# A graph-attention stack in four layers: row weights laid into PSUM through DRAM, and layer 0's sums turned back by transposes

### What is the reference?

```python
def gat(h, adj, a_src, a_dst, slope):            # layer 0: h = x, slope 0.01
    e = leaky_relu((h @ a_src)[:, None] + (h @ a_dst)[None, :], slope)
    att = softmax(where(adj > 0, e, NEG), axis=1)
    return att @ h
x = layernorm(x + gat(x, adj, a0))                      # layer 0, no linear map
x = layernorm(x + gat(x @ W1 + b1, adj, a1, slope=1))   # layer 1, no leaky relu
x = layernorm(x + gat(x @ W2 + b2, adj, a2, 0.2))       # layer 2
x = layernorm(x + elu(gat(x @ W3, adj, a3, 0.2)))       # layer 3
```

### What was edited?

Only the first superblock of layers 0, 2 and 3 still gets its row weights from diagonals and `spread_w`. For every other one ScalarE's queue writes the 512 numbers of `wcol` to a line in DRAM (`line_w`), later loads that line onto all 128 partitions (`lay_w`, 256 KB into SBUF), and later still ScalarE copies it to the PSUM bank (`copy_w`). In layer 0 these three stand behind parts 0, 1 and 2 of the superblock before, in layers 2 and 3 behind blocks 3, 10 and 18. The two matmuls, the eight pieces of the diagonals and GpSimd's low part go with the old way. In layer 0 `natural_sums` becomes four plain transposes, the weight sums are read from column 127, and VectorE fills the last column of `Z` with a small copy. Layer 0 holds its mask in two slots instead of four; slots 2 and 3 of the later layers lie where layer 0's ring was. The split blocks of layer 0 are now numbers 6 and 7 of every eight, taken in the order 0, 1, 2, 6, 3, 4, 5, 7, so that they are as many as before and stand at the same places of the sequence.

```diff
 RING = 8
 SPLITS0 = 4
 HALVES0 = 2
+SLOTS0 = 2
+OCT = 8
+F8 = 6
+ORDER0 = [0, 1, 2, 6, 3, 4, 5, 7]
 QB = 4
 QUADS = PB // QB
+OCTS = PB // OCT
+S8 = OCT - F8
+PF = OCTS * F8
+PS = OCTS * S8
+THIRDS = [0, 3, 6, 9, 12]
+SIXTHS = [0, 1, 2, 3, 4]
 LAYERS = 4
 AHEAD = 1
 JOIN = 26
...
             return ctx.enter_context(nc.semaphore(name))
 
         X = sb("X", [P, NB, D], F32)
-        mask = sb("mask", [P, PARTS, TILES * PCOLS], U8)
+        mask = sb("mask", [P, SLOTS0, TILES * PCOLS], U8)
         ident = sb("ident", [P, P], F32)
         ones = sb("ones", [P, P], F32)
         Wl = {1: sb("W1", [P, D], F32), 2: sb("W2", [P, D], F32), 3: sb("W3", [P, D], F32)}
...
             split0 = sb("split0", [P, SPLITS0, W], F32, stack)
             high0 = sb("high0", [P, HALVES0, W], F32R, stack)
             low0 = sb("low0", [P, HALVES0, W], F32R, stack)
-            y0 = sb("y0", [P, 3 * NB // QB, D], F32, stack)
-            y0_r = sb("y0_r", [P, NB // QB, 2, D], F32R, stack)
-            y0_raw = sb("y0_raw", [P, QUADS, D], F32, stack)
+            y0 = sb("y0", [P, PARTS * PF, D], F32, stack)
+            y0_r = sb("y0_r", [P, PARTS * PS, 2, D], F32R, stack)
+            y0_raw = sb("y0_raw", [P, PS, D], F32, stack)
 
             arows[0] = sb("arows0", [P, 2, D], F32, stack)
             adj_in = sb("adj_in", [P, TILES, PCOLS], I32, stack)
             bytes_in = sb("bytes_in", [P, TILES, PCOLS], U8, stack)
+
+        mask_b = sb("mask_b", [P, PARTS - SLOTS0, TILES * PCOLS], U8)
 
         with ExitStack() as stack:
...
 
             return s_before[l] + s
 
-        def is_split0(c, b):
-            return b == 1 and c % 2 == 1
+        def line_count(l, s):
+
+            return HAS_S.index(l) * (S - 1) + s
+
+        def at0(c, b):
+
+            n = 2 * c + b
+            return OCT * (n // OCT) + ORDER0[n % OCT]
+
+        def is_split0(k):
+            return k % OCT >= F8
...
             def load_part(l, s, m):
 
                 if l == 1 and isinstance(s, int):
-                    sp.wait_ge(split0_made, split0_count(S - 1, QUADS * (m + 1)))
+                    if m < SLOTS0:
+                        sp.wait_ge(mask_saved[m + SLOTS0], 16 * S)
+                        sp.wait_ge(split0_made, split0_count(S - 1, PS * (m + SLOTS0 + 1)))
+                    else:
+                        sp.wait_ge(full0_free, RING + full0_count(S, 0))
                 elif l == 1 or (l == 2 and isinstance(s, int)):
                     sp.wait_ge(pair_made, (((l - 1) * S + s - 1) * PARTS + m + 1) * CHUNKS)
                 else:
                     sp.wait_ge(split_made, split_count(l, s - 1, CHUNKS * (m + 1)))
                 sp.sem_inc(sp_waited, 1)
-                sp.dma_start(words[:, m, :], scratch[s, m].bitcast(I32)).then_inc(mask_loaded[m], 16)
+                sp.dma_start(words_of(m), scratch[s, m].bitcast(I32)).then_inc(mask_loaded[m], 16)
 
             for l in range(1, LAYERS):
...
             def keep_piece(s, m, t):
                 n = (s * PARTS + m) * TILES + t
                 act.wait_ge(piece_turned, n + 1)
-                if t == 0 and not (isinstance(s, int) and s == 0):
-
-                    act.wait_ge(split0_made, split0_count(s - 1, QUADS * (m + 1)))
-                    act.wait_ge(mask_saved[m], 16 * s)
-                nc.scalar.activation(turned[:, m, t, :], ps[:, 4 + t % 2, :], ACT.Copy)\
+                if t == 0 and m >= SLOTS0:
+
+                    act.wait_ge(split0_made, split0_count(s, PS * (m - SLOTS0 + 1)))
+                    act.wait_ge(mask_saved[m - SLOTS0], 16 * (s + 1))
+                elif t == 0 and not (isinstance(s, int) and s == 0):
+
+                    act.wait_ge(split0_made, split0_count(s - 1, PS * (m + SLOTS0 + 1)))
+                    act.wait_ge(mask_saved[m + SLOTS0], 16 * s)
+                nc.scalar.activation(turned[:, m % SLOTS0, t, :], ps[:, 4 + t % 2, :], ACT.Copy)\
                     .then_inc(piece_kept, 1)
 
...
                 to = y1_r[:, TILES * q:TILES * (q + 1), 0, :] if l == 1 else y_split_r[:, 2 * q:2 * q + 2, 0, :]
                 nc.scalar.activation(to, raw[:, q % 2, :, :], ACT.Copy).then_inc(y_high_made, 1)
 
-            def high_diag(l, s):
-
-                n = w_count(l, s)
+            def exp_w(s):
+
+                w = wcol[:, bass.ds(TILES * s, TILES)]
+                act.wait_ge(w_asked, s + 1)
+
+                act.sem_inc(act_waited, 1)
+                nc.scalar.activation(w, w, ACT.Exp, scale=1.0 - SLOPE[0]).then_inc(w_made, 1)
+                act.wait_ge(w_made, s + 1)
+
+            def line_w(l, s):
+
+                if l > 1:
+                    act.wait_ge(w_made, early_w(l) + (1 if isinstance(s, int) else 2))
+                with nc.allow_non_contiguous_dma(reason="512 numbers"):
+                    act.dma_start(w_line.rearrange("(t p) -> p t", p=P), wcol[:, bass.ds(TILES * s, TILES)])\
+                        .then_inc(w_lined, 16)
+
+            def lay_w(l, s):
+
+                n = line_count(l, s)
+                act.wait_ge(w_lined, 16 * n)
+                act.sem_inc(act_waited, 1)
+                act.wait_ge(w_spread, w_count(l, s))
+                act.dma_start(w_rows[:, :], w_line.rearrange("(a w) -> a w", a=1).broadcast_to([P, W])).then_inc(w_laid, 16)
+
+            def copy_w(l, s):
+
+                act.wait_ge(w_laid, 16 * line_count(l, s))
+                act.sem_inc(act_waited, 1)
+                nc.scalar.activation(w_sums(s), w_rows[:, :], ACT.Copy).then_inc(w_spread, 1)
+
+            def high_diag(l):
+
                 if l == 0:
-                    w = wcol[:, bass.ds(TILES * s, TILES)]
-                    act.wait_ge(w_asked, s + 1)
-
-                    act.sem_inc(act_waited, 1)
-                    nc.scalar.activation(w, w, ACT.Exp, scale=1.0 - SLOPE[l]).then_inc(w_made, 1)
-                    act.wait_ge(w_made, s + 1)
-                    nc.scalar.activation(w_high[:, bass.ds(TILES * s, TILES)], w, ACT.Copy).then_inc(w_high_made, 1)
-                if not (isinstance(n, int) and n == 0):
-
-                    act.wait_ge(w_spread, n)
-                act.sem_inc(act_waited, 1)
+                    exp_w(0)
+                    nc.scalar.activation(w_high[:, 0:TILES], wcol[:, 0:TILES], ACT.Copy).then_inc(w_high_made, 1)
                 for t in range(TILES):
-                    nc.scalar.activation(w_diag[:, 0, t, :], ident[:, :], ACT.Identity,
-                                         scale=wcol[:, bass.ds(TILES * s + t, 1)])
-
-            def low_diag(l, s):
-
-                act.wait_ge(w_low_made, s + 1 if l == 0 else early_w(l) + (1 if isinstance(s, int) else 2))
-                act.sem_inc(act_waited, 1)
+                    nc.scalar.activation(w_diag[:, 0, t, :], ident[:, :], ACT.Identity, scale=wcol[:, t:t + 1])
+
+            def low_diag(l):
+
+                act.wait_ge(w_low_made, HAS_S.index(l) + 1)
                 for t in range(TILES):
-                    last = nc.scalar.activation(w_diag[:, 1, t, :], ident[:, :], ACT.Identity,
-                                                scale=w_low[:, bass.ds(TILES * s + t, 1)])
+                    last = nc.scalar.activation(w_diag[:, 1, t, :], ident[:, :], ACT.Identity, scale=w_low[:, t:t + 1])
                 last.then_inc(diag_made, 1)
 
-            def make_diag(l, s):
-
-                high_diag(l, s)
-                low_diag(l, s)
+            def make_diag(l):
+
+                high_diag(l)
+                low_diag(l)
 
             def value0(m, k, to):
 
...
                     if m == 0 and not last:
-                        high_diag(0, s + 1)
+                        exp_w(s + 1)
+                        line_w(0, s + 1)
+                    if m == 1 and not last:
+                        lay_w(0, s + 1)
+                    if m == 2 and not last:
+                        copy_w(0, s + 1)
                     if not end or not last:
-                        high_weights0(s if not end else s + 1, (m + 1) % PARTS, 1)
-                    if m == 0 and not last:
-                        low_diag(0, s + 1)
+                        high_weights0(s if not end else s + 1, (m + 1) % PARTS, 0)
                     if m == 1 and not first:
                         normalise(0, s - 1)
 
...
                     act.wait_ge(split_free, split_count(l, s, c + 1))
                     nc.scalar.activation(split_hi[:, c % RING, :], split[:, c % RING, :], ACT.Copy)\
                         .then_inc(high_made, 1)
-                    if c == 3 and not last:
-                        make_diag(l, s + 1)
+                    if not last and c in (3, 10, 18):
+                        {3: line_w, 10: lay_w, 18: copy_w}[c](l, s + 1)
...
 
             def spread_w(l, s):
 
-                n = w_count(l, s)
+                n = HAS_S.index(l)
                 pe.wait_ge(diag_made, n + 1)
-                if isinstance(n, int) and n == 0:
+                if n == 0:
```

(90 more changed lines are left out.)

74 lines of the change are left out of this document (41 added, 33 removed).

### What does the profiler show before the change?

How to read it: one execution, slowest core, us unless ns; L and a number is a source line. 1 busy time by engine, 2 the same in 40 slices (tenths; PEclk the granted TensorE clock), 3 DMA queues, 4 the chain that set the end, 5 groups by cost and what they waited for, 6 DMA issues and landing times.

```text
span 3219.3 us, 47171 instructions
## 1 busy us (share of the span) xinstructions
PE 3142.4 (98%) x11295; PEld 1982.9 (62%) x11295; DVE 3017.8 (94%) x6607; ACT 1654.6 (51%) x2796; POOL 1849.0 (57%) x1538
## 2 busy tenths in 40 slices
PE   6999999999997999999899999999999999999998
PEld 4555555555554788888566666666655565656655
DVE  7989999999987999999999999999999999999998
ACT  6778778778774300001644444444464444444543
POOL 2333333433433311121887888888788778788876
PEclk9999999999998999999999999999999999999999
DMA  8888988888984344444122222222222222222220
GB/s 319 358 344 344 361 350 339 356 355 337 359 353 176 125 150 153 145 145 152 71 85 83 97 85 94 85 81 85 86 80 82 85 81 85 81 98 81 91 79 32
DMA packets 87377, 559.24 MB, mean 174 GB/s; under 512 B 10384, under 2 KB 11536, under 8 KB 21776
## 3 DMA queue, kind: packets, MB, share of 16 engines
q1 hardware_dynamic: 75840, 541.10, 44.0%
q10 hardware_dynamic: 11472, 17.44, 1.5%
HBM read 474.62 MB, written 71.30 MB: 170 GB/s over the span
## 4 chain that ended last, share of the span: by engine, by line
PE 67%; POOL 12%; issue 11%; DVE 8%; ACT 2%; DMA 0%; POOLq 0%; DVEq 0%; ACTq 0%
PE ps L970 20%; PE ps L1027 14%; PE ps L1033 13%; POOL split_lo L433 11%; PE ps L964 4%; PE ps L1042 4%; PE ps L1013 3%; PE ps L1043 3%; PE ps L851 3%; DVE split L1298 3%; DVE full L1298 2%; PE ps L940 2%; PE ps L1002 1%; DVE bits_r L1295 1%; DVE Z L1102 1%
## 5 line engine op out<-in xcount | busy, mean ns | idle before, releaser
L433 POOL TENSOR_TENSOR split_lo<-split,split_hi 128x512 fp32r<-128x512 f32 x1024 | 1290.2, 1292 | 285.4 <-ACT split_hi L790 280.5
L1298 DVE SCALAR_TENSOR_TENSOR full<-ps,ccol,mask 128x512 f32<-128x512 f32 x1792 | 1294.1, 740 | 31.1 <-PE ps L890 4.7
L1033 PE MATMUL ps<-full,y_full 128*128 128x512 f32 x2048 | 1049.0, 594 | 6.4 <-DVE full L1298 6.4
L790 ACT ACTIVATE split_hi<-split 128x512 fp32r<-128x512 f32 x1024 | 618.8, 628 | 690.7 <-DVE split L1298 671.5
L1298 DVE SCALAR_TENSOR_TENSOR split<-ps,ccol,mask 128x512 f32<-128x512 f32 x1280 | 944.2, 738 | 0.0
L1013 PE MATMUL ps<-split_lo,y_split_r 128*128 128x512 f32 x1024 | 789.1, 771 | 3.1 <-POOL split_lo L433 3.1
L970 PE MATMUL ps<-full,y 128*128 128x512 f32 x1536 | 762.3, 593 | 2.4 <-DVE full L1298 2.4
L451 POOL TENSOR_TENSOR low<-split,high 128x512 fp32r<-128x512 f32 x256 | 327.0, 1277 | 564.3 <-ACT high L735 564.3
L1027 PE MATMUL ps<-bits_r,y_r 128*128 128x512 f32 x2048 | 473.1, 392 | 8.7 <-POOL y_r L441 5.3
L1033 PEld LDWEIGHTS ps<-full,y_full 128*128 128x128 f32 x2048 | 382.3, 189 | 96.5 <-DVE full L1298 7.1
L1027 PEld LDWEIGHTS ps<-bits_r,y_r 128*128 128x128 f32 x2048 | 384.5, 189 | 90.9 <-POOL y_r L441 9.4
(11 more groups left out here) (142 smaller groups left out, 2462.2 us busy)
## 6 DMA issues: line engine op xcount, KB each, us to landing
adj_in<-in_adj_dram SPq DMA_DIRECT2D x256, 1024.0 KB, 8.4
mask<-mask_scratch SPq DMA_DIRECT2D x192, 1024.0 KB, 4.8
mask_scratch<-mask SPq DMA_DIRECT2D x64, 1024.0 KB, 4.3
X<-Xnew ACTq DMA_DIRECT2D x48, 256.0 KB, 4.2
X<-in_x_dram SPq DMA_DIRECT2D x4, 1024.0 KB, 11.6
out_dram<-Xnew ACTq DMA_DIRECT2D x16, 256.0 KB, 2.0
arows<-in_L_gnn_a_dram ACTq DMA_DIRECT2D x1, 128.0 KB, 5.9
W<-in_L_gnn_W_fc_dram ACTq DMA_DIRECT2D x1, 64.0 KB, 9.8
```

What stands on the lines that cost most here:

```text
L433: nc.gpsimd.tensor_tensor(split_lo[:, c % RING, :], split[:, c % RING, :], split_hi[:, c % RING, :].bitcast(F32), ALU.subtract).then_inc(l ...
L790: nc.scalar.activation(split_hi[:, c % RING, :], split[:, c % RING, :], ACT.Copy)\
L1033: pe.matmul(to, y_full[:, c, :], full[:, c % RING, :], start=opens, stop=False, skip_group_check=True).then_inc(full_free, 1)
L1298: done = nc.vector.scalar_tensor_tensor(weights, rows.rearrange("p (t i) -> p t i", t=TILES), ccols[l % 2][:, bass.ds(PB * m + c * 2 + b, ...
```

### How long did it take before?

| | |
|---|---|
| median of three runs | 3223.53 us |
| the profiled execution: its own time / its span | 3221.13 us / 3219.3 us |
| mean granted TensorE clock, share of full | 0.991 |
| TensorE busy / VectorE busy | 3142.4 us (98%) / 3017.8 us (94%) |
| ScalarE busy / GpSimd busy | 1654.6 us (51%) / 1849.0 us (57%) |
| chain that ended last | PE 67%, POOL 12%, issue 11%, DVE 8%, ACT 2% |
| DMA: moved, mean rate | 559.24 MB, 174 GB/s |

### Faster or slower?

The edit hardly moved the run time (+0.41%).

The changed kernel took 3235.93 us (median of 10 runs, 3229.61 to 3242.77) against 3223.21 us before: 1.0041 times the time before, with a 95% interval of 1.0031 to 1.0051. That is 12.7 us slower, where 26 us faster had been forecast.

What follows compares the result with a forecast made beforehand. TensorE was taken to bound the kernel; 20.7 us of spreading matmuls and 7.5 us of transposes made 28 us, or 3195 us. With 2 us taken off the gain: 3197 us, 8 times in 10 between 3189 and 3212.

Steps and rivals of the forecast that it cites:

- What left TensorE's stream: Layers 0, 2, 3: spreading matmuls gone, 45 x 0.46 = 20.7 us; layer 0: plain transposes, 7.5 us; sum 28 us.
- VectorE as the next limit in layer 3: Layer 3: VectorE has only 12 us of 600 left, so some of the 0.46 us may become waits for weights.
- the mask slots at the start of layer 1: Start of layer 1: the change of mask slots, sharing with VectorE the 2 us taken off the gain.
- off the path: Eight diagonal pieces per superblock of ScalarE and GpSimd work: their going only evens out the supply of split tiles.
- The way through DRAM has time: Row-weight line through DRAM: 256 scattered numbers landed in 10.0 us under load; the three steps stand 10 to 15 us apart.
- The rival with exactly this outcome: Layer 0: line transfers join an 88% busy DMA stream, two mask slots make ScalarE wait; 3240 us; slower by over 0.2%: 0.06.
- the slower outcome: Whole kernel: slower by over 0.2%, chance 0.06, against 0.87 for faster by over 0.2% and 0.07 for within 0.2%.

### Why was the prediction wrong?

**The main cause.** Writing the 512 row weights to DRAM as 512 packets of 4 bytes chokes the DMA stream of layer 0: in a stretch of 14 us behind it the DMA engines moved 3.05 MB instead of the 4.58 of the kernel before, some 3.6 us of their work. The 256 KB load of the line joins it on a stream that was busy for 88% of the time. ScalarE then waits for adjacency (99.6 us in all, 3.4 before), TensorE for ScalarE, and a superblock of layer 0 takes 62.83 us instead of 60.67. With both transfers done only once in layer 0, and all else as changed, the superblock took 59.75 us, and the kernel 3190.77 us, 28.4 below the 3219.2 us of the kernel before beside it.

**What left TensorE's stream: right, and in layers 0 and 2 its size too.** The forecast was 0.46 us per pair of spreading matmuls and 0.47 us per set of transposes, 28 us in all. In the kernel without the two transfers a superblock of layer 0 is 0.92 us shorter than before, and one of layer 2 0.45; the transposes hold TensorE for 0.43 us, as those of the mask did. That the whole gain is 28.4 us is partly luck: in the two traces layers 0, 2 and 3 are 13.3, 6.4 and 11.1 us shorter from their first to their last copy of sums, 30.9 together, and 3.9 us go back between layers 1 and 2 and between layers 2 and 3, for which no run here gives a reason.

**VectorE as the next limit in layer 3: wrong, on the good side.** The forecast held back 2 us for this and for the mask slots at the start of layer 1, because VectorE is busy for 98% of layer 3. A superblock there went from 51.56 to 50.75 us, 0.81 instead of 0.46, and from the last copy of sums of layer 0 to the first of layer 1 it took 58.5 us in both kernels. The forecast also called the ScalarE work that goes, eight diagonal pieces in each superblock, off the path. The 0.35 us on top speak against that in layer 3: before, a superblock took 0.44 us more there than in layer 2 (51.56 against 51.12), after only 0.07 more, and with the line written as 128 packets of 16 bytes, where ScalarE's copy of the row weights is 0.52 us longer, it took 51.3 again. No run tried this alone.

**"The way through DRAM has time": the step that failed.** The forecast asked only whether the line would come in time, and took the 10.0 us landing of a small transfer under load as the answer. That transfer, called a write of scattered numbers, was a load of 256 numbers from DRAM into SBUF at the start of the kernel, and SBUF as a target is the case that later turned out cheap. The line did come in time: in the changed kernel the only wait put down to it is one of 0.9 us. What was not asked is what the transfer does to the adjacency that shares the 16 DMA engines with it, in a stage where these were busy for 88% of the time. The rival with exactly this outcome was written down (2 to 3 us in each superblock of layer 0, 3240 us) and came within about 4 us of the 3235.93 us measured, and the slower outcome got a chance of 0.06. Its mechanism was half right: write and load did it, the two mask slots did not, since the kernel that kept the slots and dropped the transfers came out at the full gain.

**Why the price of the write was missed.** By their own durations the small packets are nothing: the 4-byte packets of ScalarE's queue have a median of 9 ns, so 512 on 16 engines are 0.3 us. The price is paid by the packets behind them. From 200 to 900 us the 8 KB packets took 365 ns in the mean instead of 326, and 233 of them took over 2 us, where before none did. Dropping the write from layer 0 brought that to 0 packets and 3195.52 us; sending its 512 packets into SBUF, to 2 packets and 3199.28 us; writing the same 2 KB to DRAM as 128 packets of 16 bytes, to 0 packets and 3202.23 us. So DRAM as the target is needed, and packets as many and as small as these 512. Whether their number, their size or their crowding in one line of 2 KB decides was not separated.

The Trainium skill, "DMA: Bandwidth & Descriptors", Specifications, says that below 512 B a transfer makes the DMA engine read, modify and write. No run here shows the reading itself, and being below 512 B is not enough for the harm: packets of 16 bytes did none that could be seen at 128 a time. The same page of the Trainium skill, Rules for kernel authors, says that a strided last dimension is lowered to one descriptor per element. The trace agrees: ScalarE's queue has 30240 packets more than before, 672 for each of the 45 lines: 512 of 4 bytes for the writing, 128 of 2 KB for the loading, and 32 more of 4 bytes, 16 with each of the two transfers.

**How write and load add up: partly open.** Over the 59.75 us of a superblock without either, the write alone cost 1.21 us (one run), the load alone 0.46 us, and both 3.08 us. That both cost more than their sum fits a stream with little idle time, where a second disturbance finds none left, but this is argued and not shown: the busy share of the DMA engines alone does not tell the cases apart, since it was 0.96 from 100 to 740 us both with write and load (62.83 us a superblock) and with the write alone (60.96). Whether it also matters that the load comes some 15 us behind the write was tried by loading one part later, but there VectorE waited some 4 us for the copy in each superblock (3262.43 us), so this stays open.

### What carries over to other kernels?

A transfer's own time and landing say nothing of its price to the others: before small transfers are put beside a stream, read how much idle time the DMA engines have in that very stage, and count the packets and where they land, not the bytes. If a column must go through DRAM, keep each partition's numbers together as one packet and put them in order on the reading side; here that alone turned 12.7 us lost into some 20 us gained (3202.23 us against 3222.08 beside it). A dip in a stream's rate counts as new only if the kernel before has none at the same place. And where a rival is written down with a row behind it (88% busy), its chance should be weighed by how thin the margin is, not by how good the main sum looks.

### What was not expected of the hardware?

Each burst of 512 writes of 4 bytes to DRAM slowed some 8 KB packets of other transfers to over 2 us (4.3 at most), against a mean of 0.33 us before, and nearly nine in ten of the slow ones started 4 to 10 us after the first of the tiny packets; the tiny packets themselves had a median of 9 ns. Even with the DMA stream mostly idle, in layers 2 and 3, a 1 MB load that met them took 12.0 us to land instead of 4.8. The same count and size into SBUF did next to nothing. The load in which 128 partitions read the same 2 KB of DRAM was not always as quick as other 2 KB packets: from 200 to 900 us those of ScalarE's queue took 84 ns in the mean in the kernel before, where they store rows, and 87 ns in the changed kernel, but 117 ns in the kernel that wrote its line only once in layer 0 and loaded it every time, where half of them are the load's.
